# A two-layer attention and FFN kernel: first stage reordered, expert products made ahead of the routing, latent values in column tiles, FFN inputs begun in the stage before

## The diff under test

1. First stage: groups 0 and 2 of the input are normalised by ScalarE, 1 and 3 by VectorE; loads are ordered by half; the rounding of the first attention weights moves from GpSimd to ScalarE, and GpSimd makes the rests in four parts each, later. The values have two pairs of banks. The layer norm and the RMS norm of the output get both scales from one chain, and the residual `Y` is written behind it.
2. Experts: part of the norm's scales is made in the last pass of the heads. Twelve gate and up products with their silu are made before and between the steps of the routing chain, and kept in memory that is free then. The routing table has 128 rows instead of 49 (the rest is zero). The sum `X + Y` moves from the entry to the last pass, and zeroing moves from VectorE to GpSimd. The loads of the second pass's weights start after the eighth step.
3. Latent attention: each head's value block has 64 columns, and its product is written to 64 of the 128 rows; before, it was padded with zeros to 128 columns and the two heads were added.
4. FFN: statistics, scales and the first three tiles' norm and rounding are made in the last latent pass; the turning of the weights is interleaved with the first tiles in the FFN's own block, and the order of VectorE's and GpSimd's work in a step changes.

```diff
@@ first stage @@
-                for n in range(2):
-                    pool.tensor_scalar(w.hi[:, n], w.raw[:, n], 1.0, None, ALU.mult).then_inc(w_hi, 1)
                 for n in range(2):
                     pool.wait_ge(w_hi, n + 1)
-                    pool.tensor_tensor(w.lo[:, n], w.raw[:, n], w.hi[:, n].bitcast(F32), ALU.subtract)
+                    for part in range(4):
+                        pool.tensor_tensor(w.lo[:, n, part], w.raw[:, n, part], w.hi[:, n, part].bitcast(F32), ALU.subtract)
+            def act_normal(act, g):
+                act.wait_ge(ln_ready, g // 2 + 1)
...
+                    last = act.activation(xn[:, g % 2, b], e.X[:, t], ACT.Identity, scale=rs[:, t:t + 1], bias=shift[:, t:t + 1])
+                last.then_inc(ln_even, 1)
...
+                    link(ve.tensor_scalar(va2[:, 1, cols], mv[:, cols, 1], 1.0 + RMS_EPS, LN_EPS * RMS_EPS, ALU.mult, ALU.add))
+                    rsqrt_steps(ve, link, va2[:, :, cols], rs2[:, :, cols], nt2[:, :, cols], nu2[:, :, cols])
...
+                normalise_input(0)
+                normal_odd(1)
+                normalise_input(1)
+                normal_odd(3)
@@ experts @@
+    AHEAD = 12
-        cw = sb("cw", [P, BATCHES, CW_ROWS])
-        cwT = sb("cwT", [CW_ROWS, BATCHES * P], F32R)
+        cw = sb("cw", [P, BATCHES, P])
+        cwT = sb("cwT", [P, BATCHES * P], F32R)
...
-            pe.matmul(c_ps[par][:], hi[0:CW_ROWS, j, SEL:WCOLS], cwT[:, cols], start=True, stop=True).then_inc(c_done, 1)
+            pe.matmul(c_ps[par][:], hi[:, j, SEL:WCOLS], cwT[:, cols], start=True, stop=True).then_inc(c_done, 1)
...
-                if not (first and i < 2):
+                if not (first and i < AHEAD):
                     pe_gate_up(pe, it, i)
...
+                    pe.wait_ge(nrm.lo_done, KT * (g + 1))
+                    pe_gate_up(pe, 0, g)
+                pe_gate_up(pe, 0, GROUPS)
+                pe_logits(pe, GROUPS - 1)
+                for i in range(GROUPS + 1, AHEAD):
                     pe_gate_up(pe, 0, i)
                 pe.wait_ge(cw_ready, 1)
@@ latent values @@
-            for h in range(2):
-                pe.wait_ge(pT_out, 2 * S + h + 1)
-                block_of = slice(KVC, 3 * KVC) if h == 0 else slice(0, 2 * KVC)
-                for b in range(GROUP):
-                    c = slice(b * P, (b + 1) * P)
-                    mm = pe.matmul(c_ps[:, c], val[:, b, block_of], pT[:, h, c], start=(h == 0 and b == 0), stop=(h == 1),
+            pe.wait_ge(pT_out, 2 * S + 2)
+            for b in range(GROUP):
+                c = slice(b * P, (b + 1) * P)
+                for h in range(2):
+                    mm = pe.matmul(c_ps[h * KVC:(h + 1) * KVC, c], val[:, b], pT[:, h, c], start=(b == 0), stop=True,
                                    skip_group_check=True)
@@ last latent pass, VectorE @@
+                    for t in range(FfnInput.AHEAD):
+                        if i == 2 * t + 2:
+                            fi.maxima(ve, t)
...
+                    if i == 0:
+                        fi.statistics(ve, 0, GROUP - 1)
+                        fi.scales(ve, 0, GROUP)
...
+                        if i == 2 * t + 4 and t < 2:
+                            fi.round(ve, t)
@@ FFN @@
             def _(pe):
+                pe_weights(pe, 0)
+                pe_weights(pe, 2)
                 pe_input(pe, 0, 0)
+                pe_weights(pe, 1)
+                pe_weights(pe, 3)
                 passes(pe, pe_pass)
```

More of the change, by code:

```diff
@@ L185, in _ @@
             def _(act):
-                act.dma_start(mask8[:], ins["mask"].rearrange("b m -> (b m)").partition_broadcast(P)).then_inc(small_in, 16)
                 act.dma_start(w.ln1[:], ins["ln1"]).then_inc(small_in, 16)
[L188 to L192, removed]
+                act_normal(act, 0)
+                act_lnT(act, 0)
+                act_lnT(act, 1)
+                act_normal(act, 2)
+                act_exp(act, 0)
+                act_lnT(act, 2)
+                act_pT(act, 0)
+                act_exp(act, 1)
+                act_lnT(act, 3)
+                act_pT(act, 1)
+                act_exp(act, 2)
+                act_pT(act, 2)
+                act_weights(act, 0)
+                act_exp(act, 3)
+                act_pT(act, 3)
+                act_weights(act, 1)
                 act.wait_ge(small_in, 32)
@@ L272, in link, with statistics @@
                     ve.wait_ge(chain, links[0])
-                def statistics(half, last):
+                def statistics(half, arriving):
                     tiles = range(half * HALF_TILES, (half + 1) * HALF_TILES)
[L277 to L282, removed]
+                    if arriving:
+                        for t in tiles:
+                            if t % GROUP == 0:
+                                ve.wait_ge(x_in[t // GROUP], 16)
+                            done = ve.bn_stats(st[:, t], e.X[:, t])
+                        link(done)
                     for t in tiles:
@@ L316, in normalise @@
[L316 to L326, removed]
-                        for b in range(GROUP):
[L328 to L331, removed]
+                    statistics(half, False)
@@ L340, in _ @@
                         maxima(g + 2)
[L341 to L350, removed]
+                    output_statistics(g)
+                    if g % 2 == 1:
+                        normalise(g // 2)
+                    if g == 2:
+                        residual(0)
+                low(0)
+                low(1)
+                residual(1)
+                low(2)
+                low(3)
 def phase_attention(nc, e, ins, w, mw, fw):
@@ L586, in dve_pass @@
                     early_statistics(ve, e.stats, e.Y, j // 2 - 1, GROUPS - 1)
+                if last and j == STEPS - 1:
+                    tile_scales(ve, mw, 0, EARLY, RMS_EPS)
         def pool_split(pool, n, which, hi_sem, lo_sem, hi_at, lo_at):
@@ L740, in norm_statistics, with add_group, tile_scales, link @@
             rsqrt_steps(ve, link, va, rs, nt, nu, lambda instruction: instruction.then_inc(n.stats_done, 1))
+def add_group(pool, e, g):
+    x, y = (a[:, g * GROUP:(g + 1) * GROUP].rearrange("p t d -> p (t d)") for a in (e.X, e.Y))
+    return pool.tensor_tensor(x, x, y, ALU.add)
+def tile_scales(ve, n, first, end, eps, src=None):
+    c = slice(first, end)
+    va, rs, nt, nu = (a[:, c] for a in (n.va, n.rs, n.nt, n.nu))
+    def link(instruction):
+        n.links += 1
+        instruction.then_inc(n.early_chain, 1)
+        ve.wait_ge(n.early_chain, n.links)
+    if src is not None:
+        for t in range(first, end):
+            last = ve.bn_stats(n.stats[:, t], src[:, t])
+        link(last)
+    for t in range(first, end):
+        last = ve.bn_aggr(n.mv[:, t], n.stats[:, t])
+    link(last)
+    link(ve.tensor_tensor(nt, n.mv[:, c, 0], n.mv[:, c, 0], ALU.mult))
+    link(ve.scalar_tensor_tensor(out=va, in0=nt, scalar=eps, in1=n.mv[:, c, 1], op0=ALU.add, op1=ALU.add))
+    rsqrt_steps(ve, link, va, rs, nt, nu, lambda instruction: instruction.then_inc(n.scales_done, 1))
 def norm_low(ve, n, g, hi, lo, weight=None):
@@ L915, in gate_vector @@
             last.then_inc(cw_ready, 1)
+            ve.wait_ge(nrm.turned, GROUPS)
+            for i in range(9, AHEAD):
+                ve_gated(ve, 0, i, True)
             for g in range(GROUPS):
@@ L920, in gate_vector, with act_norm @@
                 ve.tensor_tensor(low, cwT_ps[g][CW_LOW:CW_ROWS, :], low.bitcast(F32), ALU.subtract).then_inc(cwT_lod, 1)
+        def act_norm(act, g):
+            act.wait_ge(mw.scales_done, 1 + g // (GROUPS - 1))
+            if g >= 2:
+                act.wait_ge(nrm.turned, g - 1)
+            for b in range(GROUP):
+                t = g * GROUP + b
+                last = act.activation(nrm.xn[:, g % 2, b], e.Y[:, t], ACT.Copy, scale=nrm.rs[:, t:t + 1])
+            last.then_inc(nrm.ready, 1)
         def pe_logits(pe, g):
@@ L997, in act_pass @@
             for i in range(STEPS):
-                act_silu(act, it, i)
+                if not (first and i < AHEAD):
+                    act_silu(act, it, i)
                 if i > 0:
@@ L1057, in pool_pass @@
                 pool_low(pool, it, i)
+                if last and i % SLOTS == SLOTS - 2:
+                    g = i // SLOTS
+                    pool.wait_ge(added, 2 * ((it - 1) * GROUPS + g + 1))
+                    add_group(pool, e, g).then_inc(x_plus, 1)
                 if not last and i >= STEPS - SLOTS:
@@ L1172, in __init__, with clear_semaphores @@
         self.tab = sb("tab", [P, 6, P])
+def clear_semaphores(nc, pool):
+    used = sorted(nc.released_uncleared_semaphores)
+    while used:
+        n = 1
+        while n < len(used) and used[n] == used[0] + n:
+            n += 1
+        pool.sem_clear(range(used[0], used[0] + n))
+        used = used[n:]
 def phase_latent_prepare(nc, e, ins, z, qc_hi, qc_lo):
@@ L1588, in act_pass @@
                     act_values(act, *before)
```

(101 more changed lines are left out.)

418 lines of the change are left out of this document (219 added, 199 removed).

## What the kernel has to compute

```python
x = x + cross_attention(layernorm(x), ctx, mask)          # x, ctx: 16 x 128 x 256
x = x + ffn0(layernorm(x), ...)      # 16-head causal attention (HD 128), then experts
x = x + latent_attention(layernorm(x), ctx, seg_id, ...)  # 16 heads from latents of 64 and 96
x = x + ffn1(layernorm(x), gate_w, up_w, down_w)          # 256 -> 1024 -> 256

def ffn0(y):                          # within it
    y = y + causal_attention(rmsnorm(y, ln1_w)) @ wo
    t = rmsnorm(y, ln2_w)
    probs = softmax(t @ gate_w.T)                         # 16 experts
    cw = top 6 of probs, divided by their sum, else 0
    routed = sum_e (silu(t @ eg_w[e].T) * (t @ eu_w[e].T) * cw[:, e]) @ ed_w[e].T   # width 176
    shared = silu(t @ sg_w.T) * (t @ su_w.T) @ sd_w.T     # width 352
    return y + routed + shared

def ffn1(x):                          # q() rounds blocks of 32 to fp8 with a scale of their own
    h = silu(q(x) @ q(gate_w).T) * (q(x) @ q(up_w).T)
    return q(h) @ q(down_w).T
```

## The kernel as it stood

| | |
|---|---|
| median of 3 runs | 1713.67 us (1712.13 to 1717.99) |
| the profiled execution | 1723.1 us, span 1721.3 us |
| busy share | TensorE 90%, VectorE 51%, GpSimd 38%, ScalarE 37% |
| mean granted clock of TensorE | 0.949 |
| 0 to 107 us, up to the first product of the heads | TensorE busy 39.8 us in 0 to 110 us |
| 608 to 688 us, around the entry to the experts | TensorE busy 54.7 of 80 us, granted clock 0.50 to 0.93 |
| 1510 to 1550 us, around the entry to the FFN | TensorE busy 19.2 of 40 us, granted clock 0.50 to 0.94 |

### Its profile

The page is one execution under the profiler, slowest core; times in us unless marked ns, Lnnn a source line. Parts: engine busy times, 40 slices in busy tenths (PEclk is TensorE's granted clock), DMA queues, the critical chain, the costliest instruction groups (busy, mean ns, idle before and its releaser), DMA issues. The chain is left out here.

```text
span 1721.3 us, 25758 instructions
## 1 busy us (share of the span) xinstructions
PE 1547.6 (90%) x9584; PEld 1337.3 (78%) x9584; DVE 884.2 (51%) x1621; ACT 640.3 (37%) x1869; POOL 646.6 (38%) x535
## 2 busy tenths in 40 slices
PE   2469999999999958999999999978899999858887
PEld 2359999989999957777777777765699999747777
DVE  6653334334336665333333333446566667468885
ACT  0334444434444432222222222215355555433332
POOL 4114431231235530263453627223344444224453
PEclk9679999999999976999999999988899999979999
DMA  5020100000000010001010100022000000000000
GB/s 201 1 103 1 74 26 26 1 26 26 1 1 1 2 54 1 1 22 33 2 52 0 53 0 0 0 80 95 1 1 2 1 0 1 1 1 10 13 13 16
DMA packets 13904, 40.49 MB, mean 24 GB/s; under 512 B 1648, under 2 KB 8112, under 8 KB 12144
## 3 DMA queue, kind: packets, MB, share of 16 engines
q1 hardware_dynamic: 12960, 36.43, 6.2%
q10 hardware_dynamic: 848, 2.76, 0.4%
HBM read 37.09 MB, written 2.10 MB: 23 GB/s over the span
## 5 line engine op out<-in xcount | busy, mean ns | idle before, releaser
L1035 POOL TENSOR_TENSOR in_lo<-inner,in_hi 128x512 fp32r<-128x512 f32 x100 | 128.3, 1283 | 297.2 <-ACT in_hi L994 297.2
L1018 DVE TENSOR_TENSOR gated<-m_bank,silu 128x512 f32<-128x512 f32 x100 | 69.1, 691 | 280.1 <-PE m_bank L796 278.8
L989 ACT ACTIVATE silu<-m_bank 128x512 f32<-128x512 f32 x100 | 59.7, 598 | 354.2 <-PE m_bank L796 354.2
L602 POOL TENSOR_TENSOR b_prob<-b_prob,b_rec 128x512 f32<-128x512 f32 x64 | 66.6, 1041 | 310.5 <-DVE b_rec L571 310.5
L794 PE MATMUL m_bank<-m_hT_hi,m_hi 128*128 128x512 f32 x400 | 157.6, 394 | 0.0
L795 PE MATMUL m_bank<-m_hT_lo,m_hi 128*128 128x512 f32 x400 | 157.0, 392 | 0.0
L796 PE MATMUL m_bank<-m_hT_hi,m_lo 128*128 128x512 f32 x400 | 156.5, 391 | 0.0
L516 ACT ACTIVATE b_prob<-b_prob,b_nmax 128x128 f32<-128x128 f32 x256 | 99.3, 389 | 87.1 <-DVE b_nmax L565 87.1
L1568 ACT ACTIVATE t_prob<-t_bank,t_nmax 128x128 f32<-128x128 f32 x256 | 90.3, 369 | 91.9 <-DVE t_nmax L1642 91.9
L794 PE MATMUL m_bank<-m_hi,in_hi 128*128 128x256 f32 x400 | 122.1, 305 | 0.2 <-POOL in_lo L1035 0.2
L796 PE MATMUL m_bank<-m_hi,in_lo 128*128 128x256 f32 x400 | 111.7, 279 | 0.0
(11 more groups left out here) (306 smaller groups left out, 4515.8 us busy)
## 6 DMA issues: line engine op xcount, KB each, us to landing
m_raw<-in_w_moe SPq DMA_DIRECT2D x20, 448.0 KB, 3.4
w_raw<-in_w_attn SPq DMA_DIRECT2D x6, 1024.0 KB, 5.1
fw_raw<-in_w_ffn SPq DMA_DIRECT2D x1, 3072.0 KB, 10.1
fw_raw<-in_w_moe SPq DMA_DIRECT2D x5, 448.0 KB, 9.4
X<-in_x SPq DMA_DIRECT2D x4, 512.0 KB, 13.4
fw_raw<-in_ctxT ACTq DMA_DIRECT2D x1, 2048.0 KB, 12.3
a_ctxn<-in_ctx SPq DMA_DIRECT2D x1, 2048.0 KB, 19.4
w_raw<-in_w_attn SPq DMA_DIRECT2D x1, 2048.0 KB, 17.1
```

The costliest lines, as they stand in the source:

```text
L602: pool.tensor_tensor(prob[:, h], prob[:, h], over_groups(rec[:, j % 2, h]), ALU.mult).then_inc(norm_done, 1)
L989: act.activation(silu[:, i % 2], g_ps[i % 2][:], ACT.Silu).then_inc(silu_done, 1)
L1018: ve.tensor_tensor(gated[:, par], u_ps[par][:], silu[:, par], ALU.mult).then_inc(gated_done, 1)
L1035: pool.tensor_tensor(in_lo[:, i % RING], inner[:, i % 2], in_hi[:, i % RING].bitcast(F32), ALU.subtract).then_inc(in_lod, 1)
```

## Timing with the edit

Faster: a run takes 4.5% less time than it did.

The kernel after takes 1641.06 us (median of 4 runs, 1636.08 to 1643.55) where the kernel before took 1715.83 us (median of 4 runs, 1712.13 to 1725.53): a ratio of 0.9552, 95% interval 0.9506 to 0.9599. It is faster by 4.5%, 75 us, inside the forecast range and 15 us short of the point forecast. The profiled execution took 1636.08 us, the fastest of its four, so the two traces lie 87 us apart, more than the medians.

The account below looks back on a forecast made before the run. The prediction took TensorE, busy 90% of the span, as the bound. Its terms, 28 + 22 + 16 + 14 + 8 = 88 us, taken from 1713.7, gave 1626 us, with 1592 to 1658 in eight of ten cases.

Parts of the forecast that it names:

- First stage: Start of the kernel, some 110 us with 39.8 us of TensorE work: moved normalisation and weight rounding were to remove 28 us.
- Entry to the experts: Norm and routing chain before the experts, 608 to 688 us: twelve gate and up products fill TensorE's waits, about 22 us.
- Routing product: Expert steps: the 49-row product and late products around it cost 0.11 to 0.2 us, a hundred times: about 14 us.
- Latent values: Latent value products, 63.7 us: halved output columns save only if the two heads' halves overlap; put at 8 us.
- FFN entry: Start of the FFN: statistics-to-rounding chains move into the last latent pass, where VectorE has room; about 16 us.
- The way to the other side: Rival: 512 half-width products run serially, costing 61 us, and passes give back half the entries' 66 us: 1728 us; slower: 0.02.

## Review

### Why the prediction was right in the total, and wrong in four of its steps

**The main cause.** The kernel is faster by 75 us (1715.83 to 1641.06) mainly because two kinds of holds ended. The product that spreads the routing weights ran over 49 rows between products over 128 rows, and TensorE's weight loads stood still before and after it, a hundred times: with the 49 rows put back alone, the kernel took 1675.95 us, 35 us more, and an expert step 4.81 instead of 4.44 us (4.76 in the kernel before, so some 32 us of the 75). And long GpSimd instructions no longer stand in VectorE's way at the start: with only the rounding of the first attention weights taken off GpSimd and its rests cut in short parts, on the kernel before, it took 1701.95 instead of 1718.51 us, 17 us less. That is about half of the 33 us by which the first product of the heads came sooner (107.2 to 74.0 us); the other half, from ScalarE's share of the normalising, the order of the loads and the common chain of scales, was not taken apart.

**First stage, forecast 28 us: about right in size, and right in where the time was lost.** It became 33.2 us between the two traces, and 29.4 against a second trace with the old first stage (103.4 us). VectorE's eight normalising instructions took 21.16 us beside four long GpSimd instructions, and 2.67 us with the rounding moved. The prediction had read three VectorE instructions filling 10 us beside three of GpSimd, without saying that one engine holds the other. The Trainium skill states the rule in "SBUF — State Buffer", "Who interferes with whom": VectorE and GpSimd share a pair of ports; a VectorE instruction in a two-port mode takes it, or is kept from it, for a whole instruction, and one with two inputs in on-chip memory contends with a GpSimd instruction that reads it. The trace agrees in the effect: eight instructions with one input took 8 times as long beside GpSimd's, and a link with two inputs stood for 6.72 us; whether the first were in a two-port mode it does not show. What the prediction did not see is that the parts that GpSimd keeps run into the new scale chain: eight links of 1.2 us instead of 0.17, some 8 us. Whether these 8 us come back with the parts placed elsewhere was not tried.

**Entry to the experts, forecast 22 us from twelve early products: the step failed.** With two gate and up products ahead of the routing table instead of twelve, the kernel took 1640.01 us, the same as with twelve. The prediction took the idle and slow time around the entry for a norm and routing chain that products could fill. But TensorE waited only 3.8 us for the routing table before, since two products already stood there; the rest was the norm ahead of it, which early products cannot overtake, and there one 8-column VectorE instruction stood for 6.72 us beside GpSimd's 8.84 us addition of 4096 columns. What the entry gained, 13 to 14.5 us from the last product of the heads to the first routing product, is there with two products ahead as well. By the traces it comes with the addition moved away and the scales made sooner; no run parted these two. Twelve products ahead only move work forward: from 592 to 720 us TensorE was idle for 11.8 us with twelve and for 6.7 us with two.

**Routing product, forecast 14 us: right in its cause, too small by more than half.** It was 35 us by putting it back, and 32 by the step times of the two kernels. The prediction added the longer record of the product (504 against 391 ns) and up to as much for the late start of its neighbours, which the rows it named do not show. In fact two weight loads, the odd product's and the next one's, start only at the end of the product ahead (0.36 and 0.24 us idle): 0.29 us between the products on both sides, and 0.32 to 0.37 us a step. The Trainium skill says in "TensorEngine Tiling (Array Packing)", "Key Properties", that changing the tiling mode drains TensorE. The trace agrees: the other loads of these steps have less than 0.05 us of idle time ahead of them, these two have 0.36 and 0.24. Their idle time, 0.35 and 0.25 us, stood in the trace of the kernel before and could have been read there.

**Latent values, forecast 8 us: right.** With each head's value product written to 64 of the 128 rows, and nothing else changed, the kernel before went from 1718.51 to 1709.23 us (4 to 12 us by the interval). The two heads' halves do run side by side, busy 63.7 us before and 37.1 after. About half of that is lost to the change of shape around them: from the product ahead to the product behind it is 1.49 us instead of 1.93, 14 us in 32 steps. Of those 14 us, some 3 go into waits for ScalarE.

**FFN entry, forecast 16 us: the step failed in that the room was not free.** The entry itself did shrink, from 23.2 us between the first turned weight chunk and the first gate or up product to 7.5. But with the inputs made in the FFN again, between the turned chunks, the kernel took 1643.96 us, which the runs cannot tell from the kernel after; by the traces the move is worth 2.8 us up to the FFN's first gate or up product, and perhaps some more behind it. The prediction named no row for VectorE's room. VectorE was busy for about two thirds of the latent passes, each latent step is a chain over four engines, and while the statistics and the scales' chain ran between two of its links, TensorE worked 4.30 of 8 us, against 7.92 without them. Turning the weights beside the first tiles brought more: with that and the inputs made late, the way from the first latent product to the FFN's first gate or up product took 295.3 us, in the kernel before with only the latent values changed 301.4.

**What the prediction left out.** It priced the new order of an FFN step at nothing. That order lost 12 us: with the old order of VectorE's and GpSimd's work put back alone the kernel took 1629.45 us. VectorE waits 2.63 us in a step for a tile that ScalarE has not made yet, while inner values that TensorE needs sooner are ready; the wait of TensorE for them grew from 11.9 to 30.9 us. The way to the other side that it feared, half-width products that run one after the other and end at 1728 us, did not happen, since the halves overlap. (Its 61 us are 512 times a rounded 0.12; unrounded they are 63.7.)

That the total came out near was in part luck, as the errors offset each other: the routing product brought some 20 us more than forecast and the first stage up to 5, the entry to the experts some 8 less, the FFN entry some 13 less, and a loss of 12 us was not in the sum. The parts add up to some 80 us, measured in different runs, where the medians differ by 75.

### What to carry to other kernels

- Read a busy engine's instructions one by one before calling it loaded: VectorE at 10 of 10 us with three short instructions was held, and a long GpSimd instruction beside it was the place to look. At the start, moving that instruction brought 17 us; at the entry to the experts, ten more products to hide the chain brought nothing.
- Look at the idle time ahead of weight loads: the product whose shape differed from its neighbours' cost 0.3 to 0.4 us, where its own record was only 0.1 us longer than theirs, and padded with zero rows it took as long as they did.
- Work moved into "room" in a paced loop was not free where each step is a chain over engines. And in an engine's order of work, put what the bottleneck needs next ahead of what only fills the pipeline.

### What the runs showed of the hardware that was not expected

- Eight links of 0.17 us took 1.2 us each beside eight GpSimd parts of 1.23 us, the first of them an instruction with a single input of 16 columns. So splitting a long GpSimd instruction shortened each hold, but gave a chain of dependent links as many holds as there were parts.
- Not every VectorE instruction was held: beside GpSimd's 8.84 us addition the statistics (1.40 us for four) and their merging (0.64 us for eight) took as long as elsewhere, and the next link, with two inputs, stood for 6.72 us.
- Two column halves of 64 overlap nearly fully in this kernel: 16 products in 1.09 us instead of 1.95. Getting in and out of that shape costs 0.4 us of the 0.86 us gained.
- The product over 49 of 128 rows cost 0.37 us more a step, about one and a half times the 0.23 us that the same product needs at the pace of its neighbours.
